# Drain of a software-pipelined graph network: the last three graphs in a hand-written order, with other banks and VectorE for part of the work

## What was changed

The loops of all engines stop at TAIL = GRAPHS - 3 = 29, and the calls that were left are written out by hand in another order (SyncE's at 31). Besides:

- go of graph 30 goes to u's banks and go of graph 31 to vh's; ag of graph 30 goes to u's banks. xwx gets two buffers.
- the low parts of e (graphs 30 and 31), v (31) and at (31) move from GpSimd to VectorE.
- for graph 31, ScalarE writes both blocks of g_hi before it copies xwx; ag takes the depth in its outer loop, so that it begins on block 0 of g.
- the last normalisation: GpSimd computes only the inverse deviation, VectorE does (z - mean) * rstd for each block, and SyncE stores each block by itself.

```diff
+    TAIL = GRAPHS - 3
+        def go_bank(c):
+            return {LAST - 1: u_ps, LAST: vh_ps}.get(c, go_ps)
+        def ag_bank(c):
+            return {LAST - 1: u_ps}.get(c, go_ps)
...
+            for b in range(NB):                                       # SyncE
+                sp.wait_ge(v_res, b + 1)
+                sp.dma_start(out_rows[LAST, :, b], res[:, LAST % 2, b]).then_inc(s_last, 16)
...
+            def inverse_deviation_last():                             # GpSimd
+                gp.wait_ge(v_mv1, done(LAST) + 1)
+                nc.gpsimd.tensor_tensor(ln_var[:, 0], mv1[:, :, 1], ln_eps[:], ALU.add)
+                gp.drain()
+                nc.gpsimd.tensor_tensor(ln_rstd[:, 0], ln_var[:, 0], minus_half[:], ALU.pow).then_inc(g_rstd, 1)
...
+            def high_last_g():                                        # ScalarE
+                for b in range(NB):
+                    act.wait_ge(p_g, done_block(LAST, b))
+                    act.wait_ge(p_ag, done(LAST - 1))
+                    high(g_hi[:, b, 0:D], vh_ps[:, b, 0:D], a_g)
+                act.wait_ge(v_o, done_block(LAST - 2, NB - 1))
+                for b in range(NB):
+                    act.wait_ge(v_g, done_block(LAST, b))
+                    nc.scalar.activation(xwx[:, LAST % 2, b], vh_ps[:, b, D:2 * D], ACT.Copy).then_inc(a_xwx, 1)
...
+            def normalise_last():                                     # VectorE
+                for b in range(NB):
+                    dve.wait_ge(v_y2, done(LAST) + b)
+                    nc.vector.bn_stats(bn1[:, b], z[:, b])
+                dve.drain()
+                for b in range(NB):
+                    last = nc.vector.bn_aggr(mv1[:, b], bn1[:, b])
+                last.then_inc(v_mv1, 1)
+                dve.wait_ge(s_res[LAST % 2], landed(LAST - 2))
+                dve.wait_ge(g_rstd, 1)
+                for b in range(NB):
+                    nc.vector.tensor_scalar(res[:, LAST % 2, b], z[:, b], mv1[:, b, 0:1], ln_rstd[:, 0, b:b + 1],
+                                            ALU.subtract, ALU.mult).then_inc(v_res, 1)
...
             def go_product(c, b):                                     # TensorE
                 if here(c):
-                    if here(c - 1):
+                    if c == LAST - 1:
+                        pe.wait_ge(v_e, done(LAST))
+                    elif c == LAST:
+                        pe.wait_ge(v_v, done(LAST))
+                    elif here(c - 1):
                         pe.wait_ge(v_y2, done(c - 1))
                     pe.wait_ge(v_x1t, done(c))
-                    product(go_ps[:, b], (x1t_hi, x1t_lo), (wax_hi, wax_lo), b).then_inc(p_g, 1)
+                    product(go_bank(c)[:, b], (x1t_hi, x1t_lo), (wax_hi, wax_lo), b).then_inc(p_g, 1)
...
+            def ag_last():
+                pe.wait_ge(v_y2, done(LAST - 2))
+                pe.wait_ge(v_atlo, 1)
+                for kb in range(NB):
+                    pe.wait_ge(v_g, done_block(LAST, kb))
+                    for b in range(NB):
+                        last = product(go_ps[:, b, 0:D + ONES], (at_hi[:, LAST % 2], at_lo[:, LAST % 2]), (g_hi, g_lo), b,
+                                       (kb,), kb == 0)
+                last.then_inc(p_ag, 1)
...
+            vh_product(LAST - 2)
...
+            vh_product(LAST)
+            ev_product(LAST - 1)
+            eu_product(LAST)
+            go_product(LAST - 2, 0)
+            go_product(LAST - 2, 1)
+            ev_product(LAST)
+            transpose_x1(LAST - 1)
+            ag_product(LAST - 2)
+            go_product(LAST - 1, 0)
+            go_product(LAST - 1, 1)
+            transpose_x1(LAST)
+            ag_product(LAST - 1)
+            go_product(LAST, 0)
+            go_product(LAST, 1)
+            ag_last()
```

## The program it belongs to

```python
# layer 1: X = x, A = adj
Xw = X @ Wv + bv
e = leaky_relu(Xw @ aw[:d] (of j) + Xw @ aw[d:] (of i) + ab, 0.2)
T = A * exp(e);  T = T / (T.sum(-1) + 1e-12)
H = X @ Wk[0] + (T @ X) @ Wk[1] + (T @ T @ X) @ Wk[2] + biases
x1 = layernorm(x + relu(H))
# layer 2
agg = (A @ x1) / max(A.sum(-1), 1e-6)
out = layernorm(x1 + relu([x1, agg] @ W.T))
```

## The kernel as it stood

| | |
|---|---|
| time, median of 3 | 421.17 us (421.0 to 422.32) |
| profiled execution, its own time | 419.78 us |
| its span | 417.7 us, 8138 instructions |
| granted TensorE clock | 0.993 of full speed |
| TensorE busy | 394.8 us (95%) |
| VectorE busy | 334.0 us (80%) |
| ScalarE busy | 267.6 us (64%) |
| GpSimd busy | 309.7 us (74%) |

### One profiled run, no edit

One profiled execution on the slowest core, in us unless ns is written; L12 is line 12 of the kernel. 1 busy time (PEld: TensorE's weight loads), 2 busy tenths in 40 slices (PEclk: granted clock), 3 DMA queues, 4 the chain that ended last, 5 costly groups with the idle time before them and its releaser, 6 DMA issues.

```text
span 417.7 us, 8138 instructions
## 1 busy us (share of the span) xinstructions
PE 394.8 (95%) x2538; PEld 356.4 (85%) x2538; DVE 334.0 (80%) x889; ACT 267.6 (64%) x551; POOL 309.7 (74%) x490
## 2 busy tenths in 40 slices
PE   5899999999999999999999999999999999999751
PEld 4788999999989999998899989988999999898631
DVE  3688888888888888888888888889888888877752
ACT  3657767766676776667667766676677666766330
POOL 0056788777888877778888777888887778887652
PEclk9999999999999999999999999999999999999997
DMA  7956444443344444333444433344344331110001
GB/s 189 185 93 118 97 79 101 91 93 71 88 91 88 90 102 92 86 75 88 92 79 101 100 89 75 79 95 97 76 102 98 87 75 47 52 43 34 26 25 50
DMA packets 150329, 35.91 MB, mean 86 GB/s; under 512 B 132240, under 2 KB 149776, under 8 KB 150288
## 3 DMA queue, kind: packets, MB, share of 16 engines
q1 hardware_dynamic: 149584, 34.75, 38.8%
q10 hardware_dynamic: 704, 0.66, 0.6%
HBM read 27.00 MB, written 8.39 MB: 85 GB/s over the span
## 4 chain that ended last, share of the span: by engine, by line
PE 85%; issue 5%; POOL 3%; POOLq 2%; ACT 2%; SPq 2%; DMA 1%; DVE 0%; ACTq 0%
PE go_ps L693 30%; PE vh_ps L693 30%; PE u_ps L693 10%; PE e_ps L693 10%; PE ta_ps L701 3%; PE u_ps L726 2%; POOLq L233 1%; SPq L164 1%; DMA x<-in_x 1%; POOL res L276 1%; POOL at_lo L225 1%; POOL xw L260 1%; SPq L179 1%; ACT z L327 0%; POOLq L231 0%
## 5 line engine op out<-in xcount | busy, mean ns | idle before, releaser
L372 ACT ACTIVATE xwx<-go_ps 128x256 f32<-128x256 f32 x64 | 24.6, 384 | 52.0 <-PE go_ps L693 48.5
L225 POOL TENSOR_TENSOR xt_lo<-xt,xt_hi 128x512 fp32r<-128x512 f32 x30 | 39.0, 1302 | 19.4 <-ACT xt_hi L310 19.4
L232 POOL TENSOR_TENSOR ln_rstd<-ln_var,minus_half 128x2 f32<-128x2 f32 x64 | 44.6, 697 | 9.1
L225 POOL TENSOR_TENSOR v_lo<-v,v_hi 128x512 fp32r<-128x512 f32 x31 | 40.1, 1294 | 14.3 <-ACT v_hi L310 14.2
L489 DVE BATCH_NORM_STATS2 bn<-y 128x6 f32<-128x256 f32 x128 | 47.8, 415 | 1.2
L229 POOL TENSOR_TENSOR ln_shift<-mv,minus_one 128x2 f32<-128x2 f32 x64 | 12.5, 195 | 42.0 <-DVE mv L492 41.8
L260 POOL TENSOR_TENSOR xw<-xw,bias 128x512 f32<-128x512 f32 x32 | 41.7, 1303 | 2.2 <-ACT xw L335 2.2
L693 PE MATMUL vh_ps<-w_lo,xt_hi 128*128 128x512 f32 x128 | 42.7, 415 | 0.3 <-DVE v L609 0.3
L693 PE MATMUL go_ps<-wax_lo,x1t_hi 128*128 128x512 f32 x128 | 40.7, 399 | 2.1 <-DVE y L516 2.0
L310 ACT ACTIVATE v_hi<-v 128x512 fp32r<-128x512 f32 x32 | 20.2, 632 | 34.2 <-DVE v L609 34.0
L542 DVE SCALAR_TENSOR_TENSOR e_ps<-e_ps,row_inv,xw 128x256 f32<-128x256 f32 x64 | 28.3, 488 | 17.1 <-PE e_ps L693 17.1
(11 more groups left out here) (98 smaller groups left out, 1196.9 us busy)
## 6 DMA issues: line engine op xcount, KB each, us to landing
x<-in_x SPq DMA_DIRECT2D x32, 256.0 KB, 2.7
adjs<-in_adj SPq DMA_DIRECT2D x128, 64.0 KB, 2.5
result<-res SPq DMA_DIRECT2D x32, 256.0 KB, 2.1
xs<-in_x SPq DMA_DIRECT2D x120, 64.0 KB, 2.5
wk<-in_L_gnn_Wk SPq DMA_DIRECT2D x3, 256.0 KB, 7.4
wcat<-in_L_gnn_W SPq DMA_DIRECT2D x1, 512.0 KB, 5.0
bk<-in_L_gnn_bk SPq DMA_DIRECT2D x1, 384.0 KB, 4.6
aw<-in_L_gnn_aw ACTq DMA_DIRECT2D x1, 256.0 KB, 4.7
```

The lines of the kernel that those rows point to most:

```text
L225: nc.gpsimd.tensor_tensor(dst, src, hi.bitcast(f32), ALU.subtract).then_inc(finished, 1)
L232: nc.gpsimd.tensor_tensor(ln_rstd[:, layer], ln_var[:, layer], minus_half[:], ALU.pow)
L372: nc.scalar.activation(xwx[:, b], go_ps[:, b, D:2 * D], ACT.Copy)
```

## Measured

Run time went down by 1.3%.

The changed kernel takes 415.95 us (median of 4, 415.84 to 417.17) against 421.17 us: 5.2 us less, ratio 0.9874 with a 95% interval of 0.9846 to 0.9901. The forecast was 416.2 us.

The account below looks back on a forecast made before the run. The prediction took TensorE as full in the steady stages and waiting for the last graph's chain in the last 28 us. Gains of 4.1, 0.6, 0.8 and 0.9 us sum to 6.4, less 1.4: 5.0 us, so 416.2 us (414.0 to 418.8).

Parts of the forecast that it names:

- Where the kernel is bound: Steady stages: TensorE never waits, 13.00 us busy of 13.00; in the last 28 us it waits for the last graph's chain.
- The attention product ev of the last graph, 4.1 us earlier: Last graph: 2.2 us of waiting for v_lo gone, two products (1.45 and 0.45 us) moved behind ev; ev ends 4.1 us earlier.
- The cause of that step: Before ev of the last graph: v_lo made by VectorE, two go products covering its latency; the 2.2 us wait goes.
- The way from ev to the last go product, 0.6 us shorter: Last graph after ev: chain stays nearly as long; the other bank removes the wait for y2, counted as 0.6 us.
- What the order is worth: Ahead of the last ev: one aggregation (1.45 us) and one transposition (0.45 us) move behind it, into idle time.
- The last aggregation, 0.8 us: Last aggregation, which waited 1.30 us for g_lo: earlier g_hi and starting on block 0 save 0.8 us.
- the end, 0.9 us: Kernel's end: one GpSimd multiplication goes, the two res instructions become VectorE's and are stored block by block; 0.9 us saved.
- The deduction of 1.4 us for new waits: 1.4 us taken off for three more VectorE subtractions in busy stages and possible new waits in the three stages before.
- The way to the other side: Between 360 and 390 us: hand order starves TensorE over 7 us in all, time 422.5 us; chance of slower 0.05.

## Review

### Why the prediction came out right, and which of its terms did not

The change gave the last three of 32 graphs a hand-written order on every engine, put the go and ag products of the last two into other banks, moved some low parts and the last normalisation to VectorE and stored the last result in two blocks. The time went from 421.17 to 415.95 us. **The main cause is that the last graph's chain, which alone sets the end once TensorE has no other graph to work on, was started earlier and no longer stands behind other graphs' work, which took the hand-written order and the second bank together.** Its last go product (its x1 with both halves of W) started 2.57 us earlier: 44.65 us after the first product of the part written by hand, vh of graph 29, instead of 47.22. Neither did it alone. With the other banks alone in the old kernel it started at 46.73, with all of the change but the order at 46.80 (the clock held up by fillers), and in the new order without the other bank for graph 30 at 48.73. The last aggregation, begun on the first half of g, added 1.15 us and the shorter end 1.43 us. The granted clock was 1.00 through the drain in the traces of both kernels, so none of these 5.15 us is the clock's.

- *Where the kernel is bound.* The prediction said: TensorE's amount of work stays, the gain must come from its waits in the last 28 us. This held. Four waits of 2.21, 1.30, 2.01 and 1.30 us became five of 0.48, 0.85, 0.68, 0.37 and 0.18 us.
- *The attention product ev of the last graph, 4.1 us earlier.* Measured 3.33 us. The two products moved behind it, an aggregation and a transposition, gave what they were counted for, and an idle gap of 0.2 us between them went too. But 0.5 us was lost ahead of it (vh of graph 31 starts 24.51 us after vh of graph 29 instead of 24.00), and 0.5 us of the 2.2 us of waiting for v_lo, the low part that ev needs, was left.
- *The cause of that step.* The prediction counted the wait of 2.2 us as gone because VectorE makes v_lo and because two go products stand between eu (the first hop) and ev. Each of the two does most of it without the other. In the old order, with v_lo on VectorE, the wait fell from 2.21 to 0.62 us. With the low parts back on GpSimd and the new order kept, the wait was 0.93 us, ev started only 0.45 us later than in the changed kernel, and the kernel lost 0.67 us. How much of this is TensorE's order and how much GpSimd's, which now gets to v_lo 0.9 us sooner, no run separates.
- *The way from ev to the last go product, 0.6 us shorter.* This step failed: it became 0.76 us longer. The 0.6 us of the bank is right for the old order: the other banks alone, put into the old kernel, gave 0.58 us. The prediction had put the moved transposition and aggregation into idle time behind ev. But the transposition brings work for VectorE with it, x1t_lo of graph 30, which now stands inside the chain of graph 31 and holds its statistics back by 0.9 us. And the aggregation of graph 30 keeps TensorE 0.47 us beyond the moment when x1t_lo of graph 31 is there, where the old bank had cost 0.65 us. The bank's worth was also taken from the old order only. With graph 30 back in the old bank, its go product waited 2.91 us for y2, the sum of graph 29 that frees the bank. The bank is what lets the order work.
- *What the order is worth.* Counted in the prediction as two moved products (1.45 + 0.45 us). With everything of the change but the order, ev came 1.52 us earlier and nothing was gained by it. 1.1 us went because VectorE did the statistics of another graph before the hops of the last one, and the rest because GpSimd's inverse deviation took 1.23 us instead of 0.70 beside a subtraction of VectorE. With the clock held up by filler transpositions that kernel is 2.29 us behind the changed one in the traces, 1.6 us by the medians. The size was about right; the way was not only TensorE's order but VectorE's.
- *The last aggregation, 0.8 us, and the end, 0.9 us.* Measured 1.15 and 1.43 us: both mechanisms fit, both under-counted. The last wait for g_lo went from 1.30 to 0.18 us. The end alone, put into the old kernel, gave 1.34 us.
- *The deduction of 1.4 us for new waits.* The four terms together gave 5.15 us where their sum was 6.4, so 1.25 us were lost, close to it. Only 0.5 us of it, though, came where it had been expected, in the stages that had been full; the larger miss, 1.4 us, lies behind ev, in the step that failed. The way to the other side, over 7 us of starving between 360 and 390 us, came to no more than these 0.5 us.

The total was near because two terms that were too large (0.8 and 1.4 us) met two that were too small (0.35 and 0.5 us) and a deduction of the right size. That it came within 0.3 us of the measured 415.95 us is in part luck.

### What to carry to other kernels

When a software pipeline drains, write its last iterations as a problem of their own: find the chain of the last item and put every engine's instructions for it ahead of the older items' statistics and sums, on VectorE as much as on TensorE. A buffer's or bank's worth belongs to an order: the other banks alone gave 0.6 us, and one of them taken out of the finished order cost 2.9 us and more, so measure it in both. And look at the granted clock wherever TensorE waits two microseconds near the end: in the kernel with the old order, fillers that compute nothing gave 2.2 us back by the medians.

### What the runs showed of the hardware that was not expected

- **A wait costs more than itself.** In the kernel with the order undone the granted clock fell from 1.00 to 0.50 (2.4 to 1.2 GHz) within 1 us of the end of a wait of 1.97 us. It stayed there for some 10 us, through waits of 0.36 and 1.50 us and a product of 5 us, and a pair of 512-column matmuls took 1.05 us instead of 0.63. In the new order with graph 30 in the old bank it fell behind a wait of 2.91 us and was back some 3.5 us later. With fillers in the waits it stayed at 1.00.
- **It is not the same in every execution.** The kernel before had waits of 2.21 and 2.01 us at a granted 1.00 in its profiled execution, so such a wait does not always bring the clock down. But of 26 other executions of it 12 had a mean granted clock of 0.986 to 0.990 and a median of 422.5 us, and 14 one of 0.993 or 0.994 and a median of 421.06 us. With the order undone, three of ten executions at 0.981 or 0.982 took 420.57 to 422.48 us and seven at 0.991 to 0.993 took 417.87 to 420.27. With fillers all five were at 0.994 to 0.997 and within 0.15 us of each other. So part of the scatter goes with the clock; the 2.4 us among the seven has no cause shown. The Trainium skill, "TensorE: Matmul & The Clock Gate", section "What's actually happening", names two levels of the clock and ties them to how busy TensorE has been recently. The windows here, 1.00 and 0.50 with mixed values only at the changes, agree with the two levels.
- **VectorE holds GpSimd up.** Beside a VectorE subtraction with both inputs in SBUF, GpSimd's 0.20 us instruction took 0.55 us and its 0.69 us instruction 1.03 us; with the subtractions back on GpSimd they took 0.20 and 0.69. In the kernel with the order undone the second kind took 1.23 us. The Trainium skill, "SBUF — State Buffer", section "Who interferes with whom", says that a VectorE instruction with two SBUF inputs contends with a GpSimd instruction that reads SBUF. The traces agree. Moving small work from GpSimd to VectorE thus costs GpSimd something too.
- **The start scatters by over a microsecond.** With the same code, vh of graph 0 began at 15.15 in the profiled execution of the kernel before and at 16.51 in that of the changed one. The first u products took 0.40 us a pair in the one and 0.63 in the other, although the windows show a granted 1.00 in both. Two spans should be laid on each other behind such a stretch before their difference is explained.
